# Normalised rows reach the feature-major layout through DRAM and 32x32 turns on VectorE instead of 128x128 transposes on TensorE

**Profiler page.** How to read it: one execution, slowest core, us unless ns; L and a number is a source line. 1 busy time by engine, 2 the same in 40 slices (tenths; PEclk the granted TensorE clock), 3 DMA queues, 4 the chain that set the end, 5 groups by cost and what they waited for, 6 DMA issues and landing times. The chain is left out here.

```text
span 1833.4 us, 24430 instructions
## 1 busy us (share of the span) xinstructions
PE 1786.5 (97%) x9232; PEld 1429.9 (78%) x9232; DVE 1347.3 (73%) x2067; ACT 1092.3 (60%) x1611; POOL 783.6 (43%) x608
## 2 busy tenths in 40 slices
PE   7789999999999999999999999989999999999999
PEld 6567777777777777777777777767788888888887
DVE  5677777777777777777777777677788778778855
ACT  5376676666766666766767667655545445444542
POOL 4254544445455455444454454542323233233332
PEclk9899999999999999999999999999999999999999
DMA  9600111311201311011032011221111211211201
GB/s 316 211 24 18 53 36 40 94 45 41 70 18 52 92 30 64 29 47 64 31 86 70 18 52 47 75 87 69 47 47 62 76 47 46 92 47 46 69 24 46
DMA packets 84229, 115.82 MB, mean 63 GB/s; under 512 B 24080, under 2 KB 32656, under 8 KB 84112
## 3 DMA queue, kind: packets, MB, share of 16 engines
q1 hardware_dynamic: 78464, 105.87, 17.7%
q10 hardware_dynamic: 5648, 8.39, 1.2%
HBM read 72.30 MB, written 41.94 MB: 62 GB/s over the span
## 5 line engine op out<-in xcount | busy, mean ns | idle before, releaser
L794 POOL TENSOR_TENSOR e_l<-e,e_h 128x512 fp32r<-128x512 f32 x256 | 325.8, 1295 | 598.0 <-ACT e_h L733 598.0
L853 DVE TENSOR_TENSOR res<-px,inv 64x512 f32<-64x512 f32 x128 | 88.9, 695 | 269.6 <-ACT inv L743 269.5
L51 PE MATMUL pq<-x_h,wq_h 128*128 128x512 f32 x512 | 215.0, 420 | 1.7 <-DVE x_l L837 1.7
L51 PE MATMUL py<-wo_h,o_h 128*128 128x512 f32 x500 | 201.2, 402 | 2.1 <-DVE xr L871 2.1
L52 PE MATMUL pq<-x_l,wq_h 128*128 128x512 f32 x512 | 201.1, 393 | 0.0
L53 PE MATMUL pq<-x_h,wq_l 128*128 128x512 f32 x512 | 200.5, 392 | 0.0
L52 PE MATMUL py<-wo_l,o_h 128*128 128x512 f32 x500 | 198.2, 396 | 0.0
L53 PE MATMUL py<-wo_h,o_l 128*128 128x512 f32 x500 | 197.9, 396 | 0.0
L740 ACT ACTIVATE inv<-px 64x512 f32<-64x512 f32 x128 | 75.9, 593 | 182.0 <-PE px L617 182.0
L798 POOL TENSOR_TENSOR o_l<-o,o_h 128x512 fp32r<-128x512 f32 x128 | 166.4, 1300 | 13.6 <-ACT o_h L747 13.6
L848 DVE TENSOR_REDUCE nmax<-pg 128x8 fp32r<-128x1024 f32 x128 | 157.0, 1227 | 7.6 <-PE pg L579 3.7
(11 more groups left out here) (223 smaller groups left out, 4618.8 us busy)
## 6 DMA issues: line engine op xcount, KB each, us to landing
rows<-in_x_dram SPq DMA_DIRECT2D x16, 1024.0 KB, 5.8
xr<-in_x_dram SPq DMA_DIRECT2D x64, 256.0 KB, 2.9
x_scratch<-xr SPq DMA_DIRECT2D x64, 256.0 KB, 2.0
out_dram<-res SPq DMA_DIRECT2D x15, 1024.0 KB, 5.2
x<-x_scratch SPq DMA_DIRECT2D x12, 1024.0 KB, 7.8
rows<-x_scratch SPq DMA_DIRECT2D x4, 1024.0 KB, 7.3
wraw<-in_L_xattn_Wk_dram SPq DMA_DIRECT2D x2, 1024.0 KB, 10.3
wraw<-in_L_xattn_Wv_dram SPq DMA_DIRECT2D x2, 1024.0 KB, 8.2
```

What stands on the lines that cost most here:

```text
L51: nc.tensor.matmul(out, w_h, x_h, start=first, stop=False)
L794: nc.gpsimd.tensor_tensor(e_l[:, h, :], e32[:, h, :], e_h[:, h, :], ALU.subtract).then_inc(el_done, 1)
L853: nc.vector.tensor_tensor(res0[DH:P, :], px[DH:P, 0, :], inv0[DH:P, :], ALU.mult)
```

**Starting point.**

| | before |
|---|---|
| median of 3 runs | 1834.6 us (1833.99 to 1835.78) |
| the profiled execution | 1835.24 us, span 1833.4 us |
| PE busy | 1786.5 us, 97% |
| DVE busy | 1347.3 us, 73% |
| ACT busy | 1092.3 us, 60% |
| POOL busy | 783.6 us, 43% |
| DMA moved | 115.82 MB, mean 63 GB/s |
| mean granted clock | 0.994 |

**Reference program.**

```python
n = layernorm(x)                                   # over the 512 features
q, k, v = n @ Wq + bq, ctx @ Wk + bk, ctx @ Wv + bv
x = x + softmax(mask(q k^T / 8)) v @ Wo + bo       # per head
n = layernorm(x)
p = shift(n)                                       # the row before, zero at a batch's start
r = sigmoid((mu_r*n + (1-mu_r)*p) @ W_r^T)
h = square(relu((mu_k*n + (1-mu_k)*p) @ W_k^T))
out = x + r * (h @ W_v^T)
```

**Change tried.** The 16 transposes per tile on TensorE go for tiles 1 to 15 of both parts; tile 0 of each keeps them. In their place the normalised tile (1 MB) is stored to a DRAM scratch xn and read back by four DMAs. Each fills one quadrant of 32 partitions: partition (a, i) takes, of every row 32 t + i of the tile, the 128 features from 128 a on, a piece of 512 bytes. VectorE's transpose then turns 32x32 blocks, four instructions of 128x512 per tile, each with every fourth feature, so that chunk c holds the features 4 p + c; the weights Wq, W_k, W_r and the mu vectors are laid out in the same order. The turned rows lie in SBUF. In part 2 the low parts x_l of tiles 1 to 15 are made by GpSimd instead of VectorE, the turns stand on VectorE three units and two units ahead of the first query of the tile, and the normalisation is done two units earlier (one for tile 1). In part 3 the turns write xt directly, ScalarE's copies go, and rows are normalised two tiles ahead at the end of the step.

```diff
 ONE = 1
+QD = 32
+QUADS = P // QD
+def load_by_quadrant(sp, to, rows, landed):
+    src = rows.rearrange("(t i) (a e) -> a i t e", i=QD, e=P)
+    for a in range(QUADS):
+        sp.dma_start(to[a * QD:(a + 1) * QD, :, :], src[a]).then_inc(landed, 16)
+LANDED = 16 * QUADS
...
+            v = w.rearrange("(p c) n -> p c n" if w is d["Wq"] else "(c p) n -> p c n", p=P)
             for i in range(2):
...
         x_h = in_wraw("x_h", 0, [P, 2, DC, TOK])
+        rows_q = [in_wraw(f"rows_q{i}", i, [P, TT * QUADS, P], F32) for i in range(2)]
         at["x_l1"] = here()
-        x_l = [in_wraw("x_l0", 2, [P, DC, TOK]), sb("x_l1", [P, DC, TOK], F32R)]
+        x_t1, x_l1 = both_types("x_t1", "x_l1", [P, DC, TOK])
+        x_t32 = [in_wraw("x_t0", 2, [P, DC, TOK], F32), x_t1]
+        x_l = [in_wraw("x_l0", 2, [P, DC, TOK]), x_l1]
         at["q"] = here()
         q_h, q_l = sb("q_h", [P, QRING, TOK], F32R), sb("q_l", [P, QRING, TOK], F32R)
...
-        def x_chunks(s):
-            T, p = place(s)
-            return {3: (0, 1), 4: (2, 3)}.get(p, ()) if 0 <= T < TILES - 1 else ()
+        def x_tile(s, steps_ahead):
+            for n in range(1, TILES):
+                if s == PAIRS * n - AHEAD - steps_ahead - (n > 1 and steps_ahead > 2):
+                    return n
+            return None
         def opens_batch(p, T):
...
                 def load_x(n):
-                    sp.wait_ge(xt_done, DC * n)
+                    if n == 1:
+                        sp.wait_ge(xt_done, DC)
+                    else:
+                        sp.wait_ge(xn_out, 16 * (n - 1))
                     sp.dma_start(xa[:, :, :], x_t[n]).then_inc(xa_in, 16)
                 def load_xr(T, j):
...
                         sp.wait_ge(s_mm, PAIRS * T)
                         load_k(b, 1)
                         sp.wait_ge(pv_mm, PAIRS * T)
                         load_v(b, 1)
+                    n = x_tile(s, 4)
+                    if n is not None:
+                        sp.wait_ge(xn_ready, TT * n + TT)
+                        sp.dma_start(xn_t[n], xa).then_inc(xn_out, 16)
+                    n = x_tile(s, 3)
+                    if n is not None:
+                        sp.wait_ge(xn_out, 16 * n)
+                        if n > 1:
+                            sp.wait_ge(q_mm, PAIRS * (n - 1))
+                        load_by_quadrant(sp, rows_q[n % 2], d["xn"][n * TOK:(n + 1) * TOK, :], xq_in)
                     if s == UNITS - PAIRS - 2:
...
-                def transposes(n, c):
+                def first_transposes(c):
                     if c == 0:
-                        pe.wait_ge(xn_ready, TT * n + TT)
+                        pe.wait_ge(xn_ready, TT)
                     for j in range(TT):
-                        last = nc.tensor.transpose(x_bank(n, c)[:, j * P:(j + 1) * P], xa[:, j, c * P:(c + 1) * P], ident[:, :])
+                        last = nc.tensor.transpose(x_banks[c][:, j * P:(j + 1) * P], xa[:, j, c::DC], ident[:, :])
                     last.then_inc(xt_done, 1)
...
                         pe.wait_ge(ql_done, u)
-                    if p == 0:
-                        pe.wait_ge(xl_done, DC * n + DC)
                     w = slice(p * P, (p + 1) * P)
                     for k in range(DC):
+                        if p == 0:
+                            pe.wait_ge(xl_done, DC * n + k + 1)
...
-                    act.wait_ge(xt_done, DC * n + c + 1)
-                    nc.scalar.activation(x_h[:, n % 2, c, :], x_bank(n, c), ACT.Identity).then_inc(xh_done, 1)
+                    act.wait_ge(xt_done, DC * n + (DC if n else c + 1))
+                    x_t = x_t32[n % 2][:, c, :] if n else x_banks[c]
+                    nc.scalar.activation(x_h[:, n % 2, c, :], x_t, ACT.Identity).then_inc(xh_done, 1)
                 def q_hi(u):
                     act.wait_ge(q_mm, u + 1)
...
-                    for c in x_chunks(s):
-                        x_hi(T + 1, c)
-                    if 0 <= T < TILES - 1:
-                        if p == 0:
-                            rsqrt_seed(act, T + 1)
-                        if p in (1, 2):
-                            normalise(act, T + 1, 2 * p - 2)
-                            normalise(act, T + 1, 2 * p - 1)
+                    for half in range(2):
+                        n = x_tile(s, 2 - half)
+                        if n is not None:
+                            x_hi(n, 2 * half)
+                            x_hi(n, 2 * half + 1)
+                    n = x_tile(s, 6)
+                    if n is not None:
+                        rsqrt_seed(act, n)
+                    for half in range(2):
+                        n = x_tile(s, 5 - half)
+                        if n is not None:
+                            normalise(act, n, 2 * half)
+                            normalise(act, n, 2 * half + 1)
                     g = maxima_group(s)
                     if g is not None:
...
+                def x_lo(n, c):
+                    pool.wait_ge(xh_done, DC * n + c + 1)
+                    nc.gpsimd.tensor_tensor(x_l[n % 2][:, c, :], x_t32[n % 2][:, c, :], x_h[:, n % 2, c, :], ALU.subtract).then_inc(xl_done, 1)
                 rsqrt_seed_ffn, rest = ffn["gpsimd"](pool)
...
+                    for half in range(2):
+                        n = x_tile(s, 2 - half)
+                        if n is not None:
+                            x_lo(n, 2 * half)
+                            x_lo(n, 2 * half + 1)
                     nxt = output_at(s + 1)
                     if nxt is not None and output_of(nxt)[1] == 0:
                         add_bo(output_of(nxt)[0], output_of(nxt)[2])
...
-                def x_lo(n, c):
-                    dve.wait_ge(xh_done, DC * n + c + 1)
-                    nc.vector.tensor_tensor(x_l[n % 2][:, c, :], x_bank(n, c), x_h[:, n % 2, c, :], ALU.subtract).then_inc(xl_done, 1)
+                def first_x_lo(c):
+                    dve.wait_ge(xh_done, c + 1)
+                    nc.vector.tensor_tensor(x_l[0][:, c, :], x_banks[c], x_h[:, 0, c, :], ALU.subtract).then_inc(xl_done, 1)
+                def transpose_rows(n, c):
+                    dve.wait_ge(xq_in, LANDED * n)
+                    nc.vector.transpose(x_t32[n % 2][:, c, :], rows_q[n % 2][:, :, c::DC]).then_inc(xt_done, 1)
                 def q_lo(u):
                     dve.wait_ge(qh_done, u + 1)
...
                         maxima(UNITS - 1)
-                    if p in (PAIRS - 2, PAIRS - 1) and T + 2 < TILES:
-                        statistics(dve, T + 2, p - (PAIRS - 2))
-                    if p == 1 and 0 <= T < TILES - 1:
-                        rstd_newton(dve, T + 1)
+                    for half in range(2):
+                        n = x_tile(s, 7 - half)
+                        if n is not None:
+                            statistics(dve, n, half)
+                    n = x_tile(s, 5)
+                    if n is not None:
+                        rstd_newton(dve, n)
                     if 0 <= s - 1 < UNITS:
                         divide(s - 1)
                     if 0 <= s + AHEAD - 1 < UNITS - 1:
                         maxima(s + AHEAD - 1)
-                    for c in x_chunks(s):
-                        x_lo(T + 1, c)
+                    n = x_tile(s, 2)
+                    if n is not None:
+                        transpose_rows(n, 2)
+                        transpose_rows(n, 3)
                     if s + AHEAD < UNITS:
                         q_lo(s + AHEAD)
                     i = output_at(s)
                     if i is not None:
                         residual(i, py[:, :])
+                    n = x_tile(s + 1, 2)
+                    if n is not None:
+                        transpose_rows(n, 0)
+                        transpose_rows(n, 1)
...
+        def rows_out(n):
+            sp.wait_ge(xn_done, T3 * (n + 1))
+            sp.dma_start(xn_t[n], xn[:, :, :]).then_inc(xn_out, 16)
+        def rows_back(n):
+            if n == 1:
+                sp.wait_ge(wt_mm, DC * len(W))
+            else:
+                sp.wait_ge(xt_cp, DC * n)
+            sp.wait_ge(xn_out, 16 * n)
+            load_by_quadrant(sp, rows_q3, d["xn"][n * N3:(n + 1) * N3, :], xq_in)
         def step(n, i):
+            if n == 0:
+                rows_out(1)
+                rows_back(1)
+            elif n < LAST:
+                rows_back(n + 1)
             if not (type(n) is int and n + 3 > LAST):
                 sp.wait_ge(res_done, n * T3 + ONE)
                 sp.dma_start(x1[(i + 3) % TPB3][:, :, :], x1_t[n + 3]).then_inc(x1_in[(i + 3) % TPB3], 16)
+            if n + 2 <= LAST:
+                rows_out(n + 2)
...
-            if not (type(n) is int and n == LAST):
-                for c in range(DC):
-                    transposes(n + 1, c)
...
+                if n == 1:
+                    act.wait_ge(xt_mm, DC)
+                if n > 1:
+                    act.wait_ge(xn_out, 16 * (n - 1))
...
```

(90 more changed lines are left out.)

**Estimate beforehand.** TensorE was taken to set the time in both stages. From 1834.6 us, 51 us of transposes leave and 7 us come back at the starts and in delays elsewhere, giving 1791 us, range 1779 to 1812.

**After the run.** New time over old: 1.004, so close to no change.

The changed kernel takes 1840.46 us (median of 15 runs, 1835.77 to 1846.62) against 1833.92 us before (15 runs). The ratio is 1.004, 95% interval [1.0029, 1.005]: slower by 0.4%, where 2.4% faster was forecast. The spans of the profiled executions are 1838.8 us after and 1833.4 us before, 5.4 us apart.

What follows compares the result with a forecast made beforehand.

Steps and rivals of the forecast that it cites:

- What bounds the kernel: Attention and feed-forward stages: TensorE sets the time, busy throughout; time leaves only if its instructions leave or it must wait.
- What leaves the path: Both stages: 16 transposes per tile leave TensorE, about 1.7 us a block, thirty blocks 51 us, all on the path.
- what the new work gives back: Both stages: 6 us at attention tile 1 and the feed-forward start, 1 or 2 us for delays elsewhere; 7 in the sum.
- the clock at its full level: Both stretches the change touches: TensorE busy for the whole of each, at full granted clock.
- The lead in attention: Attention: store and load take 6 to 12 us; a lead of more than one 9 us unit covers that, except tile 1.
- The two starts: Attention tile 1, with store, load and turn within two short units, and the feed-forward start: 6 us given back.
- The feed-forward steps: Feed-forward: VectorE nearly full at 31 to 32 of 33.6 us; its 91.5 us idle ahead of first mixes can hold the turns.
- the prediction's own strongest rival: Loads land behind the output store, VectorE waits in order; 4 us lost in 30 tiles, about 1900 us; chance of slower 0.05.
- The turns: VectorE, both stages: four turns per tile at 0.7 to 1.1 us each, so 3 to 4.5 us a tile.

**Why the prediction was wrong.**

The prediction was 1791 us (1779 to 1812) with 0.93 for faster; measured were 1840.46 us against 1833.92 before.

**The main cause.** The 51 us of transposes did leave TensorE, but TensorE stood idle for 40.5 us more than before (87.4 and 46.9 us of the span), and about 14 us more went into matmuls at the lower clock behind such waits (an estimate, worked out under Clock below). This came about because the new way of the rows (store, four loads, turns on VectorE) reached engines that run in a fixed order ahead of something TensorE needed. The largest part was in attention: ScalarE waited 2.6 us for VectorE's turns with the copy of the transposed maxima, nmax_t, behind it in its order, and TensorE's scores waited about 1.5 us for that copy in every one of 14 tiles. With the copy put ahead of x_h, the high parts of the turned rows, and nothing else changed, the kernel took 1817.15 us instead of 1840.46, and the attention tile 70.65 us instead of 72.15. The rest were the two starts without a lead (tile 1 back on TensorE in both parts: 1826.99 us) and the rows landing late in every feed-forward step (normalised and loaded earlier: 1822.27 us). All three repairs together took 1787.30 us.

**What bounds the kernel, right.** TensorE was said to set the time in both stages. The kernel with all three repairs shows it again: with TensorE busy for 598 of 600 us in attention and all of 360 in the feed-forward part, an attention tile takes 1.65 us less than before, a feed-forward step 33.4 us against 35.25 on average.

**What leaves the path, right in size.** It was put at 1.7 us a tile, 51 us for 30 tiles. With all three repairs, where 28 tiles go without transposes, the kernel is 46.6 us below before; 28 times 1.7 is 48. TensorE's busy time after the change bears it out: 35.1 us less, and the estimated 14 us of lower clock on top make 49.

**The step that failed: what the new work gives back, 6 us for the starts and 1 or 2 us elsewhere.** It was about 57 us (51 and the 6.5 by which the medians differ). The prediction had the clock at its full level and no term for a fall of it behind new waits; that alone was about 14 us. The parts:

- *The lead in attention.* It was argued that more than one unit of 9 us covers the round trip of a tile through DRAM, and it did: the store took 4.3 us and a load 4.8 us to land there by the median, and VectorE waited for attention rows only once, 3.1 us. But the prediction asked when the rows arrive and not what else stands behind their consumers. ScalarE's x_h had stood behind TensorE's transposes, and cost it no wait to speak of (0.18 us in such a unit before); it now stood behind turns that VectorE does only after its divides and maxima. (It waits for all four, as x_h is written over the rows that they read; the first two were done a unit earlier.) One operation further in ScalarE's order was an operand of TensorE's next unit. The idle share of ScalarE (58% busy) says nothing on this: in-order waiting was the cost, not work. This took 24.7 us, 21 of waits and the rest of lower clock, which is all that was expected from attention (15 times 1.7).
- *The two starts.* Tile 1 in both parts has no tile of lead; this was seen, and mis-sized: 6 us for both together against 5.1 us in attention and 11.8 us in the feed-forward part. The chain there is statistics, normalisation, store, loads, turns, differences, mixes, one behind the other, and VectorE stood 8.2 us. Of the 5.1 us about 4.5, and of the 11.8 about 3.5, are matmuls at the lower clock behind the new waits. Putting tile 1 back on TensorE returned 13.5 us.
- *The feed-forward steps.* The idle time of VectorE ahead of the mixes was said to hold the turns. It held them, but not the turns and the wait for the loads, 2.4 us in a typical step: the rows were normalised last in ScalarE's step, their store was issued at 1531.2 and the loads at 1536.2 behind the output's store. The steps came to 34.2 us on average and not 33.5. This was close to the prediction's own strongest rival (loads behind the output's store, VectorE waiting in order), at a fifth of its price: 0.7 us a step instead of 4. With the normalisation and the loads earlier the steps took 33.4 to 33.6 us.
- *The turns.* 0.7 to 1.1 us each were estimated from VectorE's other 128x512 operations; they take 1.07 us. VectorE does 324 of 360 us in the feed-forward part with the earlier rows, 30.1 us of a 33.5 us step (31 to 32 forecast), and TensorE did not wait for it there.

By the Trainium skill, "VectorE: DVE Perf Modes", section "The three transpose paths", a 128x128 bf16 transpose takes 390 ns on TensorE and 311 ns on VectorE, the latter only within blocks of 32x32. The order is the other way in this case, and the measurement decides: the traces here set the price per tile of 16 f32 blocks of 128x128 at 1.7 us in TensorE's stream, 0.11 us each, and at 4.3 us for four turns on VectorE, 0.27 us each. So the move is to an engine that is slower at this work; it pays because TensorE is the full one, and only if TensorE does not come to wait behind VectorE's result.

**Clock.** The mean granted clock was 0.985 after and 0.994 before. Two attention tiles took 73.7 us and not 72.15; the windows in them:

```profile
840.00:850.00 10.00, 8.43 (x45) 6.58 (x44) 7.54 (x10) 6.58 (x10) 6.23 (x5) 0.90 0.26 88
...
1060.00:1070.00 10.00, 8.52 (x43) 6.52 (x41) 7.52 (x11) 5.67 (x9) 5.96 (x6) 0.83 0.16 54
```

The third number from the right, TensorE's clock, is 0.90 and 0.83 on average over these 10 us, a mixture of its two levels, 2.4 and 1.2 GHz. TensorE had just been idle for 1.5 us in each. Twelve like waits in the same trace were followed by no such fall. It costs 1.5 us each time, 3 us in these two tiles. With nmax_t moved, tiles 1 to 14 show none.

The larger part fell at the two starts: the clock was 0.66 from 103 to 108 us and 0.57 from 120 to 128 us in attention tile 0, and 0.50 from 1309 to 1319 us and from 1326 to 1329 us in the first feed-forward step, each time in or behind a wait of TensorE (2.44, 5.61, 8.55 and 3.60 us). Before, it stayed at 1.00 in both, also behind a wait of 2.31 us that ended at 102.14 us. TensorE's busy time times one minus the clock, summed over slices of 1 us, is 20.7 us after and 6.5 us before: an estimate of 14 us that the change lost in this way. With all three repairs it is 9.0 us. So a new wait cost more than its own length, but not each one.

**What to carry to other kernels.**

When work moves from a full engine to one with room, follow every consumer of its result down that engine's fixed order: what stands behind the first wait, and who needs it next. Here one instruction of ScalarE behind a 2.6 us wait cost as much as all attention transposes had. Count a wait of the full engine as more than its length where the clock can fall behind it. A prefetch whose lead is a whole tile needs its own answer for the first tile (keep the old way there), and its issue should stand ahead of stores that nobody waits for.

**What the runs showed of the hardware.**

- A VectorE transpose of 128x512 f32 in 32x32 blocks, read with a step of four elements, took 1.07 us (1.04 to 1.12) in all 120 cases, against 0.68 us for the 128x512 f32 subtraction from PSUM that it replaced. By the Trainium skill, "Vector Engine (DVE) Microarchitecture Reference", section "3.8 The reshape front-end and per-opcode configuration", the turn is "Pipelined to sustain one element per cycle per lane". The measured 1.07 us for 512 elements is 2.1 ns each, twice the 1.04 ns of a cycle at the 0.96 GHz that "VectorE: DVE Perf Modes" of the Trainium skill gives in its section "Specifications", so the measurement decides for this form; whether the type or the step does it was not tried.
- Loads of 256 KB in pieces of 512 bytes took 7.5 us each by the median from issue to landing in the feed-forward steps, where they were issued 0.5 us behind the output's store of 1 MB; 4.6 us in the same steps with all three repairs, where they were not; and 4.8 us in attention (5.9 us over all 120). Their issue took 1.9 us for the four in the first step and 3.7 us in a later one, where the store stood ahead of them in the queue.
- TensorE's granted clock fell to 0.50 in or behind waits of 2.44, 5.61, 8.55 and 3.60 us and behind two of 14 waits of about 1.5 us. It stayed at 1.00 behind the other twelve, behind waits of 2.09 and 2.26 us in the same trace (they ended at 1224.82 and 1636.96 us), and behind one of 2.31 us before. At 0.50 one 128x512 f32 matmul started 0.43 us after the other, at 1.00 0.23 us.
